# Graph network kernel: GpSimd copies its own gather indices instead of ScalarE

## The diff under test

ScalarE's `take_idx` goes. GpSimd copies the index columns of step k + 1 itself, one column with a `tensor_copy` in front of each of the three gathers of step k, into an `idx` of eight slots of three columns in place of four. Ahead of the gathers of a step it waits for its own copies, made a step earlier (`idx_copied`), and for `summed` directly. ScalarE still makes the copies for the first four steps. The last cycle of the loop on GpSimd is written out, so that the last step copies nothing ahead. There are 942 x 3 = 2,826 copies.

```diff
--- before.py
+++ after.py
@@ -37,6 +37,8 @@
 LEAD = 4
 STEP_TILES = (3, 3)
 ROUND = len(STEP_TILES)
+TILES_PER_STEP = STEP_TILES[0]
+IDX_SLOTS = 2 * SLOTS
 ROUND_TILES = sum(STEP_TILES)
 LEAD_TILES = LEAD // ROUND * ROUND_TILES
 GATHER_TILES = PERIOD // ROUND * ROUND_TILES
@@ -117,7 +119,7 @@
         deg_diag = sb("deg_diag", [P, 2, FOLD * WIN])
         sums = sb("sums", [P, FOLD * WIN])
         sums_p = sb("sums_p", [P, WIN])
-        idx = sb("idx", [P, SLOTS, TILES], I32)
+        idx = sb("idx", [P, IDX_SLOTS, TILES_PER_STEP], I32)
         work = sb("work", [P, node_tiles * feat])
         h_tab = sb("h_tab", [P, BLOCKS * PARTS, words], F32R)
         early_c = sb("early_c", [P, EARLY_C, feat])
@@ -251,7 +253,8 @@
         prod_ready, ab_ready = sem("prod_ready"), sem("ab_ready")
         b_stored = [[sem(f"b_stored{k}_{b}") for b in range(2)] for k in range(len(stores))]
         a_stored = [[sem(f"a_stored{k}_{b}") for b in range(2)] for k in range(len(stores))]
-        idx_ready, hot_ready, hott_ready = sem("idx_ready"), sem("hot_ready"), sem("hott_ready")
+        idx_ready, idx_copied = sem("idx_ready"), sem("idx_copied")
+        hot_ready, hott_ready = sem("hot_ready"), sem("hott_ready")
         gathered = [sem(f"gathered{u}") for u in range(SLOTS)]
         loaded = [sem(f"loaded{u}") for u in range(SLOTS)]
         dst_loaded = [sem(f"dst_loaded{u}") for u in range(SLOTS)]
@@ -546,24 +549,31 @@
                 pool.wait_ge(b_stored[k][0], 16 * ((chunks + 1) // 2))
                 pool.wait_ge(b_stored[k][1], 16 * (chunks // 2))
 
-            def gather_group(k, it):
-                s, u = it * PERIOD + k, k % SLOTS
-                pool.wait_ge(idx_ready, s + 1)
+            def gather_group(k, it, ahead=True):
+                s, u, v, w = it * PERIOD + k, k % SLOTS, k % IDX_SLOTS, (k + 1) % IDX_SLOTS
+                if k < SLOTS:
+                    pool.wait_ge(idx_ready, s + 1)
+                else:
+                    pool.wait_ge(idx_copied, (s - SLOTS + 1) * TILES_PER_STEP)
+                    pool.wait_ge(summed, s - SLOTS + 1)
                 pool.sem_inc(waited)
                 for t in range(step_tiles(k)):
+                    if ahead and k + 1 >= SLOTS:
+                        nc.gpsimd.tensor_copy(idx[:, w, t:t + 1], src_sb[:, ds(tile_of(k + 1, it) + t, 1)]
+                                              ).then_inc(idx_copied, 1)
                     pool.indirect_dma_start(
                         gath[:, u, t, :], None, b_table,
-                        bass.IndirectOffsetOnAxis(ap=idx[:, u, t:t + 1], axis=0)).then_inc(gathered[u], 16)
+                        bass.IndirectOffsetOnAxis(ap=idx[:, v, t:t + 1], axis=0)).then_inc(gathered[u], 16)
 
             for k in range(LEAD):
                 if k == SLOTS - 1:
                     pool.wait_ge(early_ready, 1)
                 gather_group(k, 0)
-            with pool.Fori(0, cycles) as it:
+            with pool.Fori(0, cycles - 1) as it:
                 for k in range(LEAD, LEAD + PERIOD):
                     gather_group(k, it)
-            for k in range(fetched - EXTRA, fetched):
-                gather_group(k, 0)
+            for k in range(fetched - EXTRA - PERIOD, fetched):
+                gather_group(k, 0, k + 1 < fetched)
 
             nc.gpsimd.iota(iota_gen[:, WIN:gen_cols], [[1, gen_cols - WIN]], base=WIN, channel_multiplier=0,
                            allow_small_or_imprecise_dtypes=True).then_inc(iota_ready, 1)
@@ -652,11 +662,6 @@
             act.wait_ge(rel_ready, kinds)
             act.wait_ge(first_ready, 1)
 
-            def take_idx(k, it):
-                s, u, n = it * PERIOD + k, k % SLOTS, step_tiles(k)
-                act.wait_ge(summed, s - SLOTS + 1)
-                nc.scalar.copy(idx[:, u, 0:n], src_sb[:, ds(tile_of(k, it), n)]).then_inc(idx_ready, 1)
-
             def weigh_b2(k, it):
                 s, u = it * PERIOD + k, k % SLOTS
                 act.wait_ge(hott_ready, s + 1)
@@ -715,8 +720,6 @@
             def cycle(c, it, first=False, final=False):
                 for j in range(PERIOD + EXTRA if final else PERIOD):
                     k = LEAD + c * PERIOD + j
-                    if k >= SLOTS:
-                        take_idx(k, it)
                     if k >= 3:
                         weigh_b2(k - 3, it)
                         rectify(k - 3, it)
```

## The program it belongs to

```python
h = jnp.maximum(_layernorm(x, axis=-1), 0.0)
tmp = concatenate([h[dst], h[src], edge_attr], axis=1)      # 48 + 48 + 32
msg = relu(tmp @ W1 + b1) @ W2 + b2                          # 128 hidden, 48 out
out = x + segment_sum(msg, dst, num_segments=12500)
```

## Where the time went without the edit

| what | value |
| --- | --- |
| time, median of 3 runs | 3663.45 us (3663.37 to 3664.18) |
| profiled execution, its time / its span | 3666.07 us / 3664.2 us |
| mean granted TensorE clock | 0.882 |
| busy: TensorE matmul / weight load | 83% / 75% |
| busy: VectorE / ScalarE / GpSimd | 62% / 47% / 75% |
| first gather from `b_table` starts / last one ends | 97.04 us / 3652.03 us |
| matmuls of L1293 waiting for `add_z` of VectorE | 568.5 us |
| `add_z` waiting for a gather to land | 515.9 us |

### Its profile

The page is one execution under the profiler, slowest core; times in us unless marked ns, Lnnn a source line. Parts: engine busy times, 40 slices in busy tenths (PEclk is TensorE's granted clock), DMA queues, the critical chain, the costliest instruction groups (busy, mean ns, idle before and its releaser), DMA issues.

```text
span 3664.2 us, 86825 instructions
## 1 busy us (share of the span) xinstructions
PE 3038.6 (83%) x18452; PEld 2748.5 (75%) x18452; DVE 2286.0 (62%) x6092; ACT 1726.7 (47%) x6025; POOL 2755.6 (75%) x2916
## 2 busy tenths in 40 slices
PE   6788888788888888888898888888887888888877
PEld 6687777677777777787787777777776777777776
DVE  8666666666666666666656565666666665656653
ACT  5445454454544444444444444444444444444542
POOL 7777777777777777777777777777777777777776
PEclk9989998999988888879879898888998888988985
DMA  9533333333333333333333333333333333333334
GB/s 277 111 98 106 101 105 100 104 101 103 104 100 99 101 103 97 104 95 105 97 102 98 102 98 102 97 104 96 103 101 98 103 96 104 97 102 96 105 93 103
DMA packets 310560, 385.84 MB, mean 105 GB/s; under 512 B 98900, under 2 KB 250261, under 8 KB 309238
## 3 DMA queue, kind: packets, MB, share of 16 engines
q0 software_dynamic: 92864, 187.75, 20.3%
q1 hardware_dynamic: 217238, 195.30, 18.7%
q10 hardware_dynamic: 208, 0.57, 0.1%
HBM read 366.25 MB, written 16.97 MB: 105 GB/s over the span
## 4 chain that ended last, share of the span: by engine, by line
PE 33%; issue 25%; POOL 21%; DMA 8%; DVE 7%; DVEq 4%; ACT 1%; SPq 0%; POOLq 0%; ACTq 0%
POOL gath L554 21%; PE ps L1293 10%; PE ps L1302 8%; PE ps L1321 8%; DMA gath<-b_table,idx 7%; DVE gath L1014 2%; DVEq L1017 2%; PE ps L1341 2%; DVE work L1063 1%; PE ps L1309 1%; PE ps L1310 1%; PE ps L1348 1%; PE ps L1330 1%; PE ps L1267 1%; DVE nodes L1030 1%
## 5 line engine op out<-in xcount | busy, mean ns | idle before, releaser
L554 POOL DMA_INDIRECT gath<-b_table,idx x2838 | 2680.8, 945 | 874.5 <-issue 809.2
L1293 PEld LDWEIGHTS ps<-rhs,lhs 96*128 96x128 f32 x5676 | 863.7, 220 | 802.8 <-issue 699.4
L1293 PE MATMUL ps<-rhs,lhs 96*128 96x128 f32 x5676 | 964.7, 314 | 592.8 <-DVE gath L1014 568.5
L1321 PE MATMUL ps<-h_tab,p_hot 128*128 128x480 f32 (+1 forms) x4104 | 1167.2, 415 | 0.0
L1014 DVE TENSOR_TENSOR gath<-ps,gath 128x384 f32<-128x384 f32 x946 | 523.0, 553 | 561.3 <-DMA gath<-b_table,idx 515.9
L1302 PE MATMUL ps<-onehot,gath 128*128 128x48 f32 x5676 | 837.3, 289 | 10.4 <-ACT gath L674 10.4
L1302 PEld LDWEIGHTS ps<-onehot,gath 128*128 128x128 f32 x5676 | 826.0, 217 | 18.1 <-ACT gath L674 11.7
L674 ACT ACTIVATE gath<-gath 128x384 f32<-128x384 f32 x946 | 490.4, 518 | 695.7 <-DVE gath L1014 691.4
L1321 PEld LDWEIGHTS ps<-h_tab,p_hot 128*128 128x128 f32 x4104 | 781.0, 211 | 43.1
L693 ACT ACTIVATE work<-ps,work 128x80 f32<-128x80 f32 x2508 | 621.5, 401 | 0.0
L1002 DVE TENSOR_SCALAR_CACHE_REDUCE lhs<-nodes 48x384 f32<-48x384 f32 x946 | 577.0, 610 | 46.9 <-issue 4.7
(11 more groups left out here) (127 smaller groups left out, 1291.7 us busy)
## 6 DMA issues: line engine op xcount, KB each, us to landing
nodes<-dst_row SPq DMA_DIRECT2D x946, 72.0 KB
lhs<-in_edge_t SPq DMA_DIRECT2D x946, 48.0 KB
gath<-b_table,idx POOLq DMA_INDIRECT x2838
rhs<-a_table SPq DMA_DIRECT2D x946, 24.0 KB
work<-key_row SPq DMA_DIRECT2D x57, 256.0 KB
nodes<-dst_row SPq DMA_DIRECT2D x73, 96.0 KB
work<-in_edge_t SPq DMA_DIRECT2D x146, 32.0 KB
b_table<-nodes SPq DMA_DIRECT2D x7, 512.0 KB, 3.5
```

The costliest lines, as they stand in the source:

```text
L554: pool.indirect_dma_start(gath[:, u, t, :], None, b_table, bass.IndirectOffsetOnAxis(ap=idx[:, u, t:t + 1], axis=0)).then_inc(gathered[u], 16)
L1293: mm = nc.tensor.matmul(ps_z[:, k % 2, t * P:(t + 1) * P], lhs[:, u, t * P:(t + 1) * P], rhs[:, u, :], start=True, stop=True)
L1321: nc.tensor.matmul(ps_run[:, q, 0:m * words].rearrange("p (j w) -> p j w", j=m), p_hot[:, t % 2, i, :], h_tab[:, first:first + BLOCKS * (m ...
```

## Timing with the edit

New time over old: 1.0606, so slower.

The changed kernel took 3886.12 us (median of 8 runs, 3884.72 to 3887.09) beside 3663.81 us for the kernel before on the same chip: a ratio of 1.0606, 95% interval 1.0595 to 1.0618, or 222 us more. The profiled execution has a span of 3884.5 us and a mean granted TensorE clock of 0.834 (before: 0.882).

A forecast was written before the change was run, and what follows sets the result against it. GpSimd's gather queue, filling 3,555 of 3,664 us, was taken as the bound; 2,826 copies x 0.08 = 226 us, less 5 to 10 of waiting, gave some 3,880 us. The forecast was 3,870 us, range 3,650 to 3,980.

The forecast's parts named there:

- GpSimd's own queue sets the end: On GpSimd, 2,838 gathers of 945 ns, each with nearly 0.30 us of issue, fill 3,555 of 3,664 us; TensorE and VectorE wait.
- ScalarE's copies are off the path: ScalarE loses 942 index copies of 195 ns, which do not lie on the path that sets the end.
- The price of a copy: On GpSimd's queue, each added one-column copy costs about 0.08 us: 2,826 x 0.08 = 226 us.
- The gap belongs to the gather that follows, and its preparation begins only after the copy: The 0.30 us before each gather is that gather's own preparation; if it starts only after the copy, each copy adds time.
- Less 5 to 10 us of waiting: Before 185 gathers released by ScalarE's index copy, about 10 us is real waiting; the change removes 5 to 10 us.
- the sum of 3,880: Kernel time if copies add 226 us to GpSimd's queue, less 5 to 10 us of waiting: some 3,880 us.
- the question whether a copy fits into the gap: Whether a one-column copy on GpSimd fits into the 0.30 us in front of each gather or lengthens the queue.
- the chance of 0.60 for slower: Chances given for the whole kernel: slower 0.60, within 0.2% 0.18, faster 0.22.
- The other case: Gather preparation runs beside the copy, copies vanish into the gap, up to 10 us of waiting goes: 3,654 us; faster 0.22.

## Afterwards

### Why the prediction was right

The main cause is the copies themselves. GpSimd's queue of gathers was nearly full before, one every 1.25 us with some 10 us of waiting in 3,555 us, and sets the end of the kernel; 2,826 copies in it made it 218 us longer, of the 222 us measured, or 0.077 us a copy. Unused copies from a fixed address, put in front of the gathers of the kernel before, gave 3877.84 us, 217 us above that kernel and nearly the 3886.12 us of the change; the new waits without the copies gave 3659.89 us beside 3661.28 us, no difference.

Point by point:

- "GpSimd's own queue sets the end": right. The gathers' stretch grew from 3555.0 to 3773.2 us, which is 218.2 of the 220.3 us by which the span grew. That VectorE waited 831.9 us for gathers to land in place of 515.9, and that TensorE's granted clock fell from 0.882 to 0.834, did not cause it: with each copy the next gather moved by the same amount, and the wait for TensorE's sums released 35 gathers only, with 6.9 us of idle in all. That ScalarE's copies are off the path is right too: the kernel with unused copies still makes them and was not slower for it.
- The price of a copy, put at about 0.08 us after small IOTAs that start 0.09 us apart: right in size, 0.077 measured, but in part by luck. How 0.08 came from 0.09 is not said, and copies do not stand 0.09 us apart: a second one starts 0.13 us after the first, and with a second one in front of each gather the kernel took 4188.14 us (one run), 302 us more, or 0.107 us for each. Had the first copy cost as much, the change would have added 302 us in place of 222. The trace shows 0.194 us for one copy; that as the price would have given 548 us. The price goes by instruction: one copy of three columns for each step, a third of the copies, took 3730.44 us, 69 us above before.
- "The gap belongs to the gather that follows, and its preparation begins only after the copy": only in part. Behind a copy the gap in front of a gather shrank from 0.30 to 0.15 us and the gather grew from 0.94 to 0.97 us, so that the gather starts 0.35 us after the last one's end in place of 0.30. A copy of 0.194 us cost 0.077, so up to 0.12 us of it lies in what was gap; if the first copy holds the engine for 0.107 us like the second, it is 0.03 us. The runs do not tell which. They show that behind the first copy no room was left. Nothing run here shows which work the gap holds. An IOTA's distance that is too small for a copy and a part of the copy that was hidden may thus have offset each other; that the price still came out near 0.08 us did not follow from the reasoning.
- "Less 5 to 10 us of waiting", which was to go with the wait for ScalarE's copy: this term was off. With the waits alone changed, idle in front of the gathers fell by 3.7 us and the gathers took 5.7 us more, and the time did not move (ratio 0.9995, 0.9986 to 1.0005, at most 5 us gained). In the changed kernel the 14 long gaps of before, 10 us, are gone, but 26 others of about 0.65 us came, 13 us, whose cause stays open. With unused copies on GpSimd, where ScalarE still copies, the old waiting is gone as well: no gap exceeds 0.4 us and nine gathers, with 1.6 us, are put down to its copy, so the slower queue mostly found the copy made. Without the term, and with the measured 0.077 us, the sum would have been 3,664 + 218 = 3,882 us.
- The forecast of 3,870 us lies 10 us below the sum of 3,880, and no reason is given. The range of 3,650 to 3,980 us covers both answers to the question whether a copy fits into the gap, so that the time lies in it says little; the choice between them lies in the chance of 0.60 for slower.
- The other case, in which the copies vanish in the gap and the kernel takes 3,654 us, would have needed gathers that start 0.30 us after the last one's end and last 0.94 us, copy or not; they started after 0.35 us and lasted 0.97.

The Trainium skill, GPSIMD Engine Reference, section 2.1 "Instruction dispatch", says that an instruction's completion does not hold back the next one on Pool. The trace agrees: the second of two copies starts 0.13 us after the first, which lasts 0.19 us.

The Trainium skill, Perfetto Trace Analysis, section "DMA Instruction — SWDGE (GPSIMD)", says that such a DMA has no start marker in the profiler. No run here shows when the work of a gather truly begins, but the 0.97 us of gathers behind a copy, beside 0.94 us of the others, warns against taking the border between gap and gather as exact.

### What to carry to other kernels

Idle time named "issue" in front of each instruction, the same to within about a hundredth of a microsecond, cannot be counted as room for more work: here a copy of 0.194 us in front of a gap of 0.30 us cost 0.077 us, and a second one 0.107. Look for real waiting in what exceeds the equal part, here 10 of the 65 us put down to ScalarE's copy. On a saturated queue count the instructions that a change adds. Neither their duration (0.194 us) nor the distance between starts (0.09 us for small IOTAs, 0.13 for two copies) was the price; a kernel with copies that nobody reads measures it directly (217 us). If such work must go there, make it wide and rare (three columns in one copy cost 69 us, in three copies 222 us). A wait that ends at another engine's copy may end hardly earlier once the copy is gone, if the copy itself waited for the same producer: with ScalarE's copy made early, about 10 us of waiting became 4 us, most of it for the sums.

### What the runs showed of the hardware

- A copy on GpSimd of 128 x 1 or 128 x 3 int32 lasts 0.194 us in the trace either way; a second one right behind it starts 0.13 us after the first.
- The gap in front of an indirect DMA depends on its neighbour: 0.30 us behind another such DMA, 0.15 us behind a copy, and the DMA is 0.03 us longer in the second case. An IOTA starts 0.02 us behind one.
- The profile may name the instruction in front as releaser where the gather needs nothing of it: "POOL spare" stood in front of 918 gathers that did not read the spare tile and had no wait of their own ahead of them.
